# A graph layer on one core: GpSimd's fetches without TensorE's signs, and 144 sorted supers in place of 148

**Profile.** How to read it: one execution, slowest core, us unless ns; L and a number is a source line. 1 busy time by engine, 2 the same in 40 slices (tenths; PEclk the granted TensorE clock), 3 DMA queues, 4 the chain that set the end, 5 groups by cost and what they waited for, 6 DMA issues and landing times.

```text
span 947.6 us, 55081 instructions
## 1 busy us (share of the span) xinstructions
PE 869.8 (92%) x23252; PEld 732.6 (77%) x23252; DVE 832.3 (88%) x2906; ACT 510.6 (54%) x1548; POOL 658.7 (70%) x636
## 2 busy tenths in 40 slices
PE   4879899899999989999989998999999898999995
PEld 1344788778888878888878887888888787888885
DVE  6577899999989999999988996999999989999974
ACT  3688655555555545555544554555555454555551
POOL 4160477777777777777777777777777777777750
PEclk9979999999999999999999998999999999999998
DMA  8869523223232222333223232333223223232322
GB/s 243 329 251 359 175 77 100 74 75 76 76 81 75 76 76 75 76 99 77 75 75 76 77 89 63 75 90 87 75 76 76 75 76 76 76 78 77 95 53 69
DMA packets 43139, 96.65 MB, mean 102 GB/s; under 512 B 15527, under 2 KB 15529, under 8 KB 42892
## 3 DMA queue, kind: packets, MB, share of 16 engines
q1 hardware_dynamic: 22750, 71.26, 21.6%
q0 software_dynamic: 19232, 19.73, 11.5%
q10 hardware_dynamic: 910, 2.11, 0.8%
HBM read 65.45 MB, written 27.61 MB: 98 GB/s over the span
## 4 chain that ended last, share of the span: by engine, by line
PE 67%; DVE 12%; DMA 7%; issue 7%; ACT 4%; POOL 3%; DVEq 0%; SPq 0%; ACTq 0%; POOLq 0%
PE ps L1334 24%; PE ps L1352 21%; PE ps L1376 7%; DVE u L1007 4%; PE ps L1390 4%; DMA u<-table,row_idx 3%; POOL u L571 2%; ACT u L640 2%; PE ps L1191 2%; PE ps L1250 2%; PE ps L1279 2%; DMA u<-rel_dram 2%; DVE u L996 2%; PE ps L1233 1%; DMA table<-u 1%
## 5 line engine op out<-in xcount | busy, mean ns | idle before, releaser
L571 POOL DMA_INDIRECT u<-table,row_idx x564 | 592.8, 1051 | 206.7 <-issue 128.0
L708 ACT CAST u<-ps 128x384 bf16<-128x384 f32 (+1 forms) x666 | 291.7, 477 | 317.5 <-PE ps L1334 313.5
L1334 PE MATMUL ps<-parts,u 128*128 128x192 bf16 x3626 | 338.4, 247 | 0.7 <-ACT key_p L630 0.6
L1334 PEld LDWEIGHTS ps<-parts,u 128*128 128x128 bf16 x3626 | 290.8, 98 | 14.6 <-issue 9.9
L1352 PE MATMUL ps<-u 32*64 32x272 bf16 (+1 forms) x15392 | 277.9, 275 | 7.4 <-issue 6.4
L1007 DVE TENSOR_SCALAR u<-iota_key,z_sb 128x272 bf16<-128x272 f16 x1258 | 275.5, 288 | 8.0 <-DVE win_x L914 7.8
L1352 PEld LDWEIGHTS ps<-u 32*64 32x64 bf16 x15392 | 214.9, 104 | 49.0 <-issue 27.6
L996 DVE TENSOR_SCALAR u<-u,node_id 128x2048 bf16<-128x2048 f16 (+1 forms) x222 | 164.1, 768 | 39.7 <-DMA u<-rel_dram 39.3
L725 ACT COPY u<-ps 128x272 f32<-128x272 f32 (+3 forms) x296 | 99.4, 421 | 55.9 <-PE ps L1352 52.9
L1376 PE MATMUL ps<-u,w_cat 128*64 128x136 f32 x1184 | 86.9, 285 | 3.0 <-issue 1.6
L1376 PEld LDWEIGHTS ps<-u,w_cat 128*64 128x64 f32 x1184 | 74.6, 137 | 3.5 <-issue 1.9
(11 more groups left out here) (138 smaller groups left out, 665.8 us busy)
## 6 DMA issues: line engine op xcount, KB each, us to landing
u<-rel_dram SPq DMA_DIRECT2D x74, 544.0 KB
table<-u SPq DMA_DIRECT2D x24, 1024.0 KB, 4.9
u<-table,row_idx POOLq DMA_INDIRECT x564
rel_dram<-rel_row SPq DMA_DIRECT2D x74, 4.2 KB
out<-h_sb SPq DMA_DIRECT2D x3, 224.0 KB
out<-h_sb ACTq DMA_DIRECT2D x3, 224.0 KB
msg_x<-table,spill_row POOLq DMA_INDIRECT x37
w_cat<-weight SPq DMA_DIRECT2D x2, 256.0 KB, 5.1
```

Source lines behind the costliest of these rows:

```text
L571: pool.indirect_dma_start(out=msg_p[:, b, j, :], out_offset=None, in_=table, in_offset=bass.IndirectOffsetOnAxis(ap=row_idx[:, j, m:m + 1] ...
L708: act.copy(msg_s[:, u % MB, 0:width, :].rearrange("p q c -> p (q c)"), ps[gather_bank(u)][:, 0:width * ROW]).then_inc(s_gev, 1)
L1334: last = pe.matmul(there, hot[:, n % HRING, t - q * SK, q * P:(q + 1) * P], parts[:, t, :], start=t == blocks[0], stop=t == blocks[-1])
```

**Starting point.**

| | before |
|---|---|
| time, median of 3 runs (lowest to highest) | 951.53 us (949.67 to 957.9) |
| span of the profiled execution | 947.6 us |
| PE busy | 869.8 us (92%) |
| DVE busy | 832.3 us (88%) |
| GpSimd (POOL) busy | 658.7 us (70%) |
| ACT busy | 510.6 us (54%) |
| share of the chain that ended last: PE / DVE / DMA / issue | 67% / 12% / 7% / 7% |

**Task.**

```python
# x (6250, 64), 200000 edges sorted by dst, 16 relations, weight (16, 64, 64)
h = jnp.maximum(_layernorm(x, axis=-1), 0.0)
for r in range(num_rels):
    mask = etypes == r
    msg = msg + h_src * mask[:, None] @ weight[r]      # h_src = h[src]
out = x + segment_sum(msg, dst, num_segments=6250)
```

**Patch.** The count of supers falls from 148 to 144 (72 pairs and 36 groups of four in place of 74 and 37), and the 3456 edges of four supers go to the fetched tiles: 99 batches with 591 tiles in place of 94 with 564. With the spill fetches that is 627 fetches in place of 601. The signs, the choice of their matmuls and GpSimd's wait for them go; the planned time of a fetch is its place in an even row.

```diff
-    NS, SJ, TP, SQ, SK, SW, GR = 148, 8, 108, 17, 3, 17, 4
+    NS, SJ, TP, SQ, SK, SW, GR = 144, 8, 108, 17, 3, 17, 4
...
     for i in range(FETCHES):
         at = FIRST + (LAST - FIRST) * i / FETCHES
         four = i - len(tile_time)
         spills = four < NGR and starts[2 * four + 1] <= at or len(tile_time) == PALL
         at = max(at, starts[2 * four + 1]) if spills else at
-
-        go = min((s for s in range(len(spots)) if spots[s] >= due), key=lambda s: abs(spots[s] - at))
-        due = spots[go] + LEAST
-        go_spots.append(go)
         spilled_fetch.append(four if spills else None)
         if not spills:
-            tile_time.append(max(at, spots[go]))
+            tile_time.append(at)
...
-            def wait_for_sign():
-                begun[0] += 1
-                pool.wait_ge(s_go, begun[0])
-
             def fetch_spilled():
                 w = spilled_fetch[begun[0]]
                 b = w % 2
-                wait_for_sign()
+                begun[0] += 1
                 pool.wait_ge(s_xwin, w + 1)
...
                     while spilled_fetch[begun[0]] is not None:
                         fetch_spilled()
-                    wait_for_sign()
+                    begun[0] += 1
                     pool.indirect_dma_start(
...
-            def spot(ins):
-                if passed[0] in signs:
-                    ins.then_inc(s_go, 1)
-                passed[0] += 1
```

More of the change, by code:

```diff
@@ L150, in gnn_program @@
     ends_bank = lambda q, t: t == NT - 1 or q % 2 == 1 and t == q * SK + SK - 1
-    spots, starts, now = [], [], 0.0
+    starts, now = [], 0.0
     for i, (n, c) in enumerate(STREAM):
@@ L156, in gnn_program @@
         for q in ranges_of(n, c):
[L157 to L160, removed]
+            now += 0.082 * len(range(q * SK, min(q * SK + SK, NT)))
         now += 0.22 * (permuted(n, c) is not None) + 0.12 * (turned(n, c) is not None) + 0.25 * (spill_ranked(n, c) is not None)
@@ L164, in gnn_program @@
             for b in banks_of(*STREAM[i - 1]):
-                for q in range(2 * b, min(2 * b + 2, SQ)):
-                    now += 0.125
-                    spots.append(now)
+                now += 0.125 * len(range(2 * b, min(2 * b + 2, SQ)))
                 now += 0.125 if 2 * b + 1 < SQ else 0.063
@@ L170, in gnn_program @@
         if n >= 2 and n % 2 == 0 and c == weigh_at:
[L171 to L174, removed]
+            now += 0.13 * R
     starts.append(now)
-    FIRST, LAST, LANDED, LEAST = 0.0, now - 20.0, 5.0, 1.0
+    FIRST, LAST, LANDED = 0.0, now - 20.0, 5.0
     FETCHES = PALL + NGR
-    spilled_fetch, tile_time, go_spots = [], [], []
-    due = 0.0
+    spilled_fetch, tile_time = [], []
     for i in range(FETCHES):
@@ L364, in gnn_program @@
         s_gp = [sem(f"s_gp{k}") for k in range(PRING)]
-        s_hotp, s_sump, s_go = sem("s_hotp"), sem("s_sump"), sem("s_go")
+        s_hotp, s_sump = sem("s_hotp"), sem("s_sump")
         s_over = sem("s_over")
@@ L1308, in _ @@
                         sort_turn(g)
-            signs, passed = set(go_spots), [0]
-            def spot(ins):
-                if passed[0] in signs:
-                    ins.then_inc(s_go, 1)
-                passed[0] += 1
             def gather(n, c):
@@ L1337, in gather @@
                             last.then_inc(s_gat, 1)
-                        else:
-                            spot(last)
             def sum_sorted(n, c):
@@ L1361, in sum_sorted @@
                         sums(q, 0, 0)
-                        spot(sums(q, 1, 1))
+                        sums(q, 1, 1)
                     if len(both) == 2:
@@ L1377, in weigh @@
                                      start=first, stop=r >= R - 2 and g == NGR - 1)
-                    if r < R - 1:
-                        spot(last)
                     if r == R // 2 - 1:
```

**Forecast.** The prediction took TensorE and GpSimd as joint bounds before, GpSimd's fetches after: last tile's fetch near 941 us, 3 to 4 us landing, 24.5 us to the end, about 969 us; predicted 968 us, range 925 to 982 us.

**Outcome.** Change in run time: +3.3%.

| | before | after |
|---|---|---|
| time, median of 4 runs beside each other | 950.73 us (949.67 to 957.9) | 983.0 us (982.4 to 984.45) |
| ratio, 95% interval | | 1.0332 (1.0302 to 1.0361) |
| span of the profiled execution | 947.6 us | 980.7 us |
| mean granted clock of TensorE over the span | 0.984 | 0.955 |
| PE / DVE / GpSimd busy | 869.8 / 832.3 / 658.7 us | 872.6 / 819.6 / 684.3 us |

The account below looks back on a forecast made before the run.

Parts of the forecast that it names:

- GpSimd fetches without a break and the signs don't hold it: Steady part: 601 fetches 1.35 us apart, 0.30 us gap regardless of TensorE events; nearly the same period expected without signs.
- The way to the other side: GpSimd's gap falls to 0.2 us or less, TensorE sets the end, about 928 us; faster by over 1%: 0.36.
- Two pairs less are worth 22 us, and 27 tiles cost TensorE 2.4 us: TensorE's work: two pairs at 11 us each go, 27 fetched tiles come; alone it would end near 928 us.
- 627 fetches take 842 us from 102 us on: GpSimd's fetches: 627 at 1.24 us plus 64 us of lengthening, from 102 to 944 us; start some 3 us earlier.
- scaling with the pairs: GpSimd's fetches: the 66 us by which DVE and DMA lengthen them, scaled by 72/74, giving 64 us.
- The end: After the last tile's fetch near 941 us: landing 3 to 4 us later, then 24.5 us from last gathered sum.
- The sum: Whole kernel: GpSimd's fetches, last tile's landing and the stretch after it total about 969 us; predicted 968 us.

**Why the prediction was right in its direction and in what sets the pace, and came out 15 us short.**

The main cause, shown: the kernel is 32 us slower (983.0 against 950.73 us) because GpSimd issues 627 indirect fetches in place of 601, back to back, 1.35 us apart. Leaving 91 of them out, with every sum of TensorE kept, brought 983 us down to 925 us. The removal of the signs (the semaphore of TensorE that GpSimd waited for before each fetch) has no part in the loss: alone it gave 952.45 us beside 950.82 us (ratio 1.001, 0.998 to 1.0039), while 144 supers with the signs kept took 988.55 us (ratio 1.0385).

- *GpSimd fetches without a break and the signs don't hold it.* Right. The tell in the trace of before was a gap of 0.30 us that is the same whether a TensorE event, none, or two or three further waits precede the fetch. After the change it is 0.30 us still, with no wait in front of most fetches.
- *The way to the other side: the gap shrinks without a wait, and the kernel takes 928 us.* It did not shrink. With 91 fetches left out the changed kernel took 925 us, but that 928 us comes so near is in part luck. It was 947.6 us less 22 for two pairs plus 2 for tiles; the two pairs are worth less, as the next point says, and the 947.6 us still held some 14 us of waiting on fetches (148 supers with 86 fetches left out took 937.06 us beside 950.82 us). The two errors nearly cancel.
- *Two pairs less are worth 22 us, and 27 tiles cost TensorE 2.4 us.* About 12 us were measured in place of 20, between 148 and 144 supers with fetches left out in both (937.06 and 925.17 us, the second from two runs). The intervals of the two runs just touch, so the 12 us are uncertain by some 8. None of it was to be had in the changed kernel.
- *627 fetches take 842 us from 102 us on.* This is the step that failed by most: the count and the even spacing held, and both sizes were too small, by 8 us together. The start was 104.84 us and not 102: no sign held the first fetch, the table's last write did, as the releaser now says (`DMA table<-u`), and taking signs away gained 0.5 us (105.33 to 104.84; between profiled executions with equal supers 1.5 us) and not 3. And the period was 1.3505 us, not 842 / 627 = 1.343 us: 627 of them are 847 us, of which 69 us lie above 1.24 us each, where 64 were allowed by scaling with the pairs. That DMA has a part in this lengthening, as the sum had it, no run shows. So the last tile's fetch started at 948.99 us and not 941 us. The period itself varies: in the profiled executions of the five kernels that fetch without pause it was 1.347 to 1.363 us, which is 10 us over 626 periods.
- *The end: the last tile "lands some 3 to 4 us later, and from the last gathered sum to the end it took 24.5 us".* This step failed in its mechanism, at 3.4 us. The 24.5 us held (980.7 - 955.84 = 24.9 us). But the last sum came 6.9 us after the start of the last tile's fetch, not 3.5 us, since it did not wait for the fetch at all: TensorE's last wait for a tile ended at 922.50 us, 58.2 us before the end, and from there on it worked through its own order with all tiles in time. In the kernel before, the same distance was 923.09 - 915.66 = 7.4 us and could have been read from this row beside the last sum. With 8 us for start and period, 969 becomes 980.7 us.

```profile
915.66 0.94 POOL L571 DMA_INDIRECT u<-table,row_idx  x1 [0.30 <-issue]
```

- *The sum stood on the profiled span.* 947.6 us is one execution, 3 to 4 us under the median it was meant for (950.7 to 951.5 us). After the change the span of 980.7 us lies 2.3 us under the median of 983.0 us. The forecast of 968 us went out without this, and the range ended at 982 us, 1 us under the time measured.

What the prediction did not speak of is the clock. TensorE's busy time stayed at 872.6 us though two pairs of work had gone, and this is the granted clock. Worked out from its mean, as an estimate, TensorE spent 2 x 0.045 x 980.7 = 88 us at the lower level of 1.2 GHz, and before the change 2 x 0.016 x 947.6 = 30 us. Most of its falls stand behind a wait for a tile, but not every wait brings one: around the wait of 3.14 us that ended at 340.39 us the clock stayed at 1.00. Granted clock (third number from the end of a row) over four neighbouring stretches of the changed kernel, with the wait of 2.89 us between 627 and 630 us:

```profile
620.00:627.00 7.00, 6.54 (x202) 5.38 (x199) 6.75 (x21) 4.58 (x15) 5.78 (x5) 1.00 0.42 106
627.00:629.00 2.00, 0.12 (x6) 0.01 (x2) 2.00 (x9) 0.00 (x0) 1.39 (x3) 0.97 0.09 18
629.00:636.00 7.00, 5.98 (x55) 5.61 (x56) 3.58 (x21) 0.02 (x1) 5.42 (x6) 0.52 0.15 30
636.00:642.00 6.00, 6.00 (x183) 5.27 (x181) 2.85 (x9) 3.79 (x11) 4.53 (x5) 1.00 0.43 123
```

TensorE's instructions there, and `weigh` once more at two places behind the last wait for a tile, first at a clock of 0.79 (920 to 928 us) and then at full clock:

```profile
630.02 0.86 PE L1361 MATMUL ps<-u 128*64 128x32 f32 x12 [2.89 <-DMA u<-table,row_idx]
630.65 2.09 PE L1349 MATMUL ps<-u,w_cat 128*64 128x136 f32 x16
...
923.13 2.09 PE L1349 MATMUL ps<-u,w_cat 128*64 128x136 f32 x16
...
926.67 1.25 PE L1309 MATMUL ps<-parts,u 128*128 128x192 bf16 x13
...
945.80 1.13 PE L1349 MATMUL ps<-u,w_cat 128*64 128x136 f32 x16
...
948.12 1.23 PE L1309 MATMUL ps<-parts,u 128*128 128x192 bf16 x13
```

The slower matmuls are a consequence of the many fetches: with 91 fetches left out the clock was 0.991 again. That they cost next to nothing here is argued and was not tested alone. From its first fetch to its last GpSimd never paused longer than 0.32 us, so up to 922.50 us a slower TensorE filled time in which it would have waited. Only behind that last wait could the clock cost time, and there `weigh` and what follows it took 926.67 - 923.13 = 3.5 us in place of 948.12 - 945.80 = 2.3 us.

**What to carry to other kernels.**

When an engine's instructions follow each other with one constant gap whatever they wait for, that engine is full, even at 70% "busy": count its instructions times the period, gap included, before giving it more work. Work moved from one full engine to another pays only up to the balance; here that lay at or under the 601 fetches of before. A wait that vanishes from its row when the order is changed may stand at the next semaphore under "issue", so look there before calling it gone: with the sums planned one pair later the changed kernel still took 983.46 us, and its 43.2 us of waits for tiles had become 39.9 us at the matmuls that multiply by the weights.

**What the runs showed of the hardware that was not expected.**

The fetches of the changed kernel have a floor of 0.94 us and a mean of 1.04 us. How long one takes goes with the operation of DVE that is running when it starts. The 169 fetches that started in the TENSOR_SCALAR of 128x272 (`u<-iota_key,z_sb`) took 0.95 us on average; the 28 that started in the TENSOR_TENSOR of 128x2048 (`spill_hot`) took from 0.98 us, with 0.16 us of the operation left, to 2.01 us, with 1.20 us left. Timeline of GpSimd and DVE in the changed kernel:

```profile
620.78 1.26 DVE L852 TENSOR_TENSOR spill_hot<-iota_slot,spill_rank 128x2048 f16<-128x2048 f16 x1
620.92 1.92 POOL L554 DMA_INDIRECT u<-table,row_idx  x1 [0.30 <-issue]
```

The fetch that began 0.14 us into the DVE operation of 1.26 us took 0.98 us longer than the floor, a little less than the 1.12 us that the operation still ran. The Trainium skill, "SBUF — State Buffer", section "🔬 SBUF: two separate sides", names a port pair that GpSimd and DVE, the latter in a two-port mode, take in turns, each for a whole instruction; these fetches are in line with it, but no run here took such an operation away, so the cause of the long fetches stays open. All that lies above the floor, whatever its cause, is eight per cent of the period: 1.35 us against 0.94 + 0.30 = 1.24 us.
